# A 16-head attention layer: score tiles of half the queries of two heads instead of all queries of one head

## What was changed

The 128 queries (columns of the stationary tile) of a score matmul were all positions of one head; they are now 64 positions of each of two heads. Queries lie in SBUF in pairs of heads, in the order batch, half of the positions, head, position. The first half of the positions needs own keys 0 to 63 only, and its matmul streams 192 keys instead of 256; its last 64 columns hold the mask alone. The mask is written by two matmuls, of 128 and 64 columns, whose stationary has 64 rows: the 64 x 64 identity twice side by side. The writers and readers of the queries use the new order: ScalarE's copy from PSUM, the rotation on GpSimd and VectorE, the sums of squares (per window eight matmuls of 256 columns in four column groups of the array, where there were four of 512), and the transposes of the probabilities put the positions back in order. Two small VectorE copies at the program's start make the new stationary.

```diff
+        ident2b = sb("ident2b", P, BF16)
...
+        def l1x_pair(w, s_):
+            return wk((w % 2) * 2048 + s_ * 1024, 1024)
...
         def l1x_q(w, hh):
-            return wk((w % 2) * 2048 + hh * G, G)
+            return l1x_pair(w, hh // 2).rearrange("p (b i e k) -> p b i e k", i=2, e=2, k=64)[:, :, :, hh % 2, :]
...
-                t = r3(pool_rot, P)
-                bc = lambda ap, lo, n: ap[lo:lo + n, :].unsqueeze(1).to_broadcast([n, 4, P])
+                t = pool_rot.rearrange("p (b i k) -> p b i k", i=2, k=64)
+                bc = lambda ap, lo, n: r3(ap[lo:lo + n, :], 64).unsqueeze(1).to_broadcast([n, 4, 2, 64])
...
-                            turn(kk, kcos, ksin)
+                            turn(kk.rearrange("p b (i k) -> p b i k", k=64), kcos, ksin)
                         else:
-                            turn(r3(l1x_q(w, what), P), qcos, qsin)
+                            turn(l1x_q(w, what), qcos, qsin)
...
-                        mm(r3(o, D)[:, :, P:D], identb[:, :], r3(causalb[:, 0:2 * P], P), True, True)
+                        nc.tensor.matmul(o[:, P:D], ident2b[0:64, :], causalb[0:64, 0:P], start=True, stop=False, skip_group_check=True)
+                        nc.tensor.matmul(o[:, 2 * D - 64:2 * D], ident2b[0:64, :], causalb[0:64, 0:64], start=False, stop=False, skip_group_check=True)
                         for i in range(2):
-                            ins = nc.tensor.matmul(o[:, i * D:(i + 1) * D], l1x_q(t // 4, 2 * s_ + i)[:, r * P:(r + 1) * P],
-                                                   wk(8192 + (t // 4 % 2) * 1024 + r * D, D), start=False, stop=True, skip_group_check=True)
+                            n = 192 + 64 * i
+                            ins = nc.tensor.matmul(o[:, i * D:i * D + n], l1x_pair(t // 4, s_)[:, r * D + i * P:r * D + (i + 1) * P],
+                                                   wk(8192 + (t // 4 % 2) * 1024 + r * D, n), start=False, stop=True, skip_group_check=True)
...
-                        for h in range(4):
-                            ins = mm(o[32 * h:32 * h + 32, :], cst("ones")[:, 0:32], l1x_sq(1 + h), True, True)
+                        for e in range(2):
+                            for n in range(4):
+                                half = r3(l1x_sq(1 + 2 * (n // 2) + e), P)[:, :, 64 * (n % 2):64 * (n % 2) + 64]
+                                ins = nc.tensor.matmul(r3(o[32 * n:32 * n + 32, :], P)[:, :, 64 * e:64 * e + 64], cst("ones")[:, 0:32],
+                                                       half, start=e == 0, stop=True, skip_group_check=True)
...
-                            ins = nc.tensor.transpose(o[:, j * P:(j + 1) * P],
+                            ins = nc.tensor.transpose(r3(o[:, j // 2 * D:j // 2 * D + D], P)[:, :, j % 2 * 64:j % 2 * 64 + 64],
...
-                        f(l1x_q(w, hh), bank(j), ACT.Copy).then_inc(*act_step())
+                        f(l1x_q(w, hh), bank(j).rearrange("p (b i k) -> p b i k", i=2, k=64), ACT.Copy).then_inc(*act_step())
...
+                for i in range(2):
+                    v.tensor_copy(ident2b[0:64, 64 * i:64 * i + 64], cst("ident", 0, 64)[:, 0:64]).then_inc(*dve_step())
```

More of the change, by code:

```diff
@@ L2446, in rotate @@
                 h = lambda ap, lo: ap[lo:lo + 64]
-                t = r3(rot, P)
-                bc = lambda ap, lo: ap[lo:lo + 64, :].unsqueeze(1).to_broadcast([64, 4, P])
+                t = rot.rearrange("p (b i k) -> p b i k", i=2, k=64)
+                bc = lambda ap, lo: r3(ap[lo:lo + 64, :], 64).unsqueeze(1).to_broadcast([64, 4, 2, 64])
                 v.tensor_tensor(h(t, 0), h(q, 64), bc(sin, 64), ALU.mult).then_inc(*dve_step())
@@ L2451, in rotate @@
                 dve.wait_ge(*dve_last())
-                v.tensor_tensor(q, q, tb(cos), ALU.mult).then_inc(*dve_step())
+                v.tensor_tensor(q, q, r3(cos, 64).unsqueeze(1).to_broadcast([P, 4, 2, 64]), ALU.mult).then_inc(*dve_step())
                 dve.wait_ge(*dve_last())
@@ L2461, in first_turn @@
                     dve.wait_ge(act_to_dve.sem, act_to_dve.next())
-                    rotate(kk, kcos, ksin)
+                    rotate(kk.rearrange("p b (i k) -> p b i k", k=64), kcos, ksin)
                     for hh in range(2):
                         dve.wait_ge(act_to_dve.sem, act_to_dve.next())
-                        rotate(r3(l1x_q(0, hh), P), qcos, qsin)
+                        rotate(l1x_q(0, hh), qcos, qsin)
                 if r == 1:
```

## What the kernel has to compute

```python
q = rms_norm((x @ wq).reshape(B, L, 16, 128), q_norm_w)      # L = 128
k = rms_norm((x @ wk).reshape(B, L, 4, 128), k_norm_w)
k_ctx = rms_norm((h_ctx_kv @ wk_ctx).reshape(B, T, 4, 128), k_norm_w)   # T = 128
q = q * cos + rotate_half(q) * sin
k = k * cos + rotate_half(k) * sin
k_full = jnp.concatenate([k_ctx, k], axis=1)                 # repeated for 4 heads each
causal = jnp.where(j > i, -jnp.inf, 0.0)
mask = jnp.concatenate([jnp.zeros((L, T)), causal], axis=1)
scores = jnp.einsum('blhd,bmhd->bhlm', q, k_full) * scale + mask
probs = jax.nn.softmax(scores, axis=-1)
out = jnp.einsum('bhlm,bmhd->blhd', probs, v_full).reshape(B, L, 2048) @ wo
```

## Where the time went without the edit

| | before |
|---|---|
| median of 3 runs | 1538.31 us (1536.23 to 1540.87) |
| span of the profiled execution | 1538.9 us |
| TensorE matmul busy | 1388.0 us, 90% |
| VectorE busy | 912.7 us, 59% |
| ScalarE busy | 766.8 us, 50% |
| GpSimd busy | 453.6 us, 29% |
| mean granted TensorE clock | 0.957 |
| the score matmuls (L1151) in the chain that ended last | 3% |

### Its profile

How to read it: one execution, slowest core, us unless ns; L and a number is a source line. 1 busy time by engine, 2 the same in 40 slices (tenths; PEclk the granted TensorE clock), 3 DMA queues, 4 the chain that set the end, 5 groups by cost and what they waited for, 6 DMA issues and landing times.

```text
span 1538.9 us, 25724 instructions
## 1 busy us (share of the span) xinstructions
PE 1388.0 (90%) x9822; PEld 880.0 (57%) x9840; DVE 912.7 (59%) x1665; ACT 766.8 (50%) x1847; POOL 453.6 (29%) x400
## 2 busy tenths in 40 slices
PE   7868999999899879999999989988996888888799
PEld 3534565555466545666666764654663545546636
DVE  6694322224578655645555787945787576575632
ACT  3362111111778567777776457448776453362230
POOL 3140000000000268886881000110924235314100
PEclk9888999999999999999999999998998788989989
DMA  8020211001200300000000100020001100000000
GB/s 255 14 96 1 67 49 44 1 0 63 102 2 2 125 0 7 8 8 7 8 8 1 76 23 1 1 82 1 3 2 71 56 0 3 3 1 3 29 1 28
DMA packets 21854, 48.12 MB, mean 31 GB/s; under 512 B 1506, under 2 KB 16995, under 8 KB 20580
## 3 DMA queue, kind: packets, MB, share of 16 engines
q1 hardware_dynamic: 21732, 46.47, 8.7%
HBM read 41.22 MB, written 5.24 MB: 30 GB/s over the span
## 4 chain that ended last, share of the span: by engine, by line
PE 67%; DVE 19%; ACT 6%; issue 4%; POOL 4%; DMA 0%; DVEq 0%; ACTq 0%; POOLq 0%
PE PS L862 48%; PE PS L1092 5%; DVE work L2568 4%; PE PS L1151 3%; PE PS L957 3%; PE PS L1392 2%; ACT work L1697 2%; PE PS L874 2%; PE PS L1189 2%; DVE small L2040 1%; PE PS L1421 1%; DVE work L2186 1%; DVE X L2547 1%; DVE work L2536 1%; POOL work L795 1%
## 5 line engine op out<-in xcount | busy, mean ns | idle before, releaser
L862 PE MATMUL PS<-XT,WB 128*128 128x512 f32 (+1 forms) x688 | 300.0, 594 | 5.1 <-DVE XT L2066 2.8
L862 PEld LDWEIGHTS PS<-XT,WB 128*128 128x128 f32 (+1 forms) x688 | 126.7, 190 | 149.1 <-issue 145.4
L1697 ACT ACTIVATE work<-PS,small 128x128 f32<-128x128 f32 x512 | 137.7, 416 | 45.2 <-DVE small L2371 45.2
L2261 DVE TENSOR_TENSOR work<-PS,work 128x512 f32<-128x512 f32 x48 | 33.1, 691 | 168.4 <-PE PS L862 168.4
L1625 ACT ACTIVATE work<-PS 128x512 f32<-128x512 f32 x48 | 28.7, 597 | 193.6 <-PE PS L862 193.6
L647 POOL TENSOR_SCALAR small<-small 128x4 f32<-128x4 f32 x22 | 5.0, 229 | 405.9 <-DVE small L2043 405.8
L2371 DVE TENSOR_REDUCE small<-PS 128x4 f32<-128x512 f32 x128 | 80.5, 684 | 41.2 <-PE PS L862 39.8
L862 PE MATMUL PS<-XT,WA 128*128 128x512 f32 (+2 forms) x224 | 97.7, 596 | 6.1 <-DVEq L2571 3.7
L2568 DVE SCALAR_TENSOR_TENSOR work<-PS,vec,work 128x508 f32<-128x508 f32 (+2 forms) x108 | 80.2, 742 | 14.4 <-DVE work L2568 7.2
L1092 PE MATMUL PS<-WB,work 128*128 128x256 f32 x384 | 86.9, 379 | 0.5 <-DVE work L2266 0.5
L1092 PEld LDWEIGHTS PS<-WB,work 128*128 128x128 f32 x384 | 72.8, 190 | 18.3 <-issue 7.7
(11 more groups left out here) (375 smaller groups left out, 2893.7 us busy)
## 6 DMA issues: line engine op xcount, KB each, us to landing
WB<-in_l0f SPq DMA_DIRECT2D x8, 768.0 KB, 7.6
WB<-in_l1x SPq DMA_DIRECT2D x1, 6144.0 KB, 18.2
WB<-in_l0f SPq DMA_DIRECT2D x32, 96.0 KB, 7.3
WB<-in_l2f SPq DMA_DIRECT2D x1, 3072.0 KB, 10.5
WA<-in_l3a SPq DMA_DIRECT2D x1, 2624.0 KB, 8.9
WB<-in_l3f SPq DMA_DIRECT2D x1, 2064.0 KB, 7.8
WA<-in_l1f SPq DMA_DIRECT2D x1, 2056.0 KB, 11.2
C<-in_ctx SPq DMA_DIRECT2D x2, 1024.0 KB, 7.0
```

What stands on the lines that cost most here:

```text
L862: mm = lambda o, l, r, s, e: nc.tensor.matmul(o, l, r, start=s, stop=e)
L1697: f(wk(12288 + (u % 8) * G + h * P, P), bank(j)[:, h * P:(h + 1) * P], ACT.Exp, bias=sm(704 + (u % 8) * 4 + h, 1)).then_inc(*act_step(*([j ...
L2261: v.tensor_tensor(l0f_h(m)[:, lo:lo + G], bank(j), l0f_s(m)[:, lo:lo + G], ALU.mult).then_inc(*dve_step(j))
```

## Expected

TensorE was taken to set the pace from 588 to 831 us. A net 0.05 us a tile over 56 tiles, 2.8 us (up to 3.1), against 0.4 us for sums of squares, gave about 2.5 us less: 1535.8 us, range 1531 to 1540.

## On the chip

Change in run time: +0.64%.

The changed kernel takes 1551.05 us (median of 6 runs, 1548.13 to 1553.23) against 1538.01 us for the kernel before (6 runs). The ratio is 1.0064, 95% interval 1.0045 to 1.0083, that is 7 to 13 us slower (the two medians lie 13.0 us apart), where 2.5 us less had been forecast. The profiled execution took 1553.23 us, its span is 1551.4 us.

What follows compares the result with a forecast made beforehand.

Steps and rivals of the forecast that it cites:

- the cost of the mask: Two mask matmuls of 128 and 64 columns plus the fp32 load behind: 0.165 us a score tile, 0.06 more than before.
- The first window: Layer's first four steps, 551 to 588 us: TensorE idles 6.9 of 37 us, so savings there mostly fill idle time.
- The 64 columns left out: Score matmuls: leaving 64 columns out of both passes of one matmul saves 0.109 us a tile, at 0.85 ns a column.
- The split mask: Score tiles: mask as two matmuls with the fp32 load behind the short one, 0.06 us more than the single mask.
- the forecast 0.05 us: Net saving per score tile, columns left out against dearer mask: 2.8 us over 56 tiles, up to 3.1 with all 64.
- The rival: GpSimd's query turns over 64-element pieces a third longer, 182 to 242 us; first window grows about 8; 1544 us; slower 0.09.
- The sums of squares: Four column groups become four quads of half width: 0 to 0.1 us more for each of eight, 0.4 in all.
- all of TensorE's saving: TensorE time saved in 56 of 64 score tiles should reach the end, as TensorE is busy 242.64 of 243 us there.

## Looking back

### Why the prediction was wrong

The prediction was 1535.8 us, 2.5 us less; the kernel became about 10 us slower (ratio 1.0064), outside the range of 1531 to 1540 us.

**Main cause.** The mask's stationary has 64 rows, all other matmuls around it 128. Going over to 64 rows and back costs TensorE 0.21 us in each of the 64 score tiles of the changed kernel, in a stretch that TensorE sets: over the 56 tiles of the stretch 12 us, against 2.7 us that the rest of the change saves there. With 128 rows put back into the changed kernel the tile went from 1.14 to 0.93 us, and the slowdown was gone (ratio to before 1.0005, interval 0.9978 to 1.0033). With 64 rows put into the kernel before, and nothing else, a tile went from 0.97 to 1.28 us and the kernel became 0.92% slower. With the same 64-row matmuls merely grouped, so that there was one changeover in and out for two tiles, the slowdown was gone as well (1.0005, 0.9986 to 1.0024), and the stretch fell from 253.2 to 245.0 us; of these 8.2 us the changeovers saved, one in each of the stretch's 28 steps of two tiles, account for about 6 (0.21 us each), and the rest is one weight load a step that no longer stands behind a short mask (0.08 us each).

The traces give the size of each part. On the way in it is 0.095 us (the wait from the last matmul to the mask is 0.31 us instead of 0.216). On the way out it is about 0.09 us behind the short mask (0.119 instead of 0.028 us), and the first score pass becomes 0.02 us longer (0.267 instead of 0.246). In the kernel before with 64 rows it becomes 0.10 us longer (0.320 instead of 0.216), since its weight load had been hidden there and no longer is; hence 0.31 us a tile there and 0.21 here. The Trainium skill, in "TensorEngine Tiling (Array Packing)", section "Key Properties", states: "Changing tiling mode (not just tile) drains the TensorE". The traces agree: a matmul of the other shape waits 0.09 us longer, and one of the same shape behind it does not.

**The step that failed.** What failed is a term of the sum, the cost of the mask. The prediction counted the new mask pair as 0.05 + 0.115 = 0.165 us, by columns and by the load behind the short one, and took the change of the stationary from 128 to 64 rows as free. In the kernel after, the wait ahead, the pair and what is lost in the first score pass add up to 0.095 + 0.066 + 0.119 + 0.104 = 0.38 us. With 128 rows the pair and the exposed load take 0.056 + 0.028 + 0.083 = 0.167 us, so the price was right for a pair that the kernel did not have. (Its 0.115 us, from 3.68 us for 32 matmuls, holds the modelled end of the last one; from start to start these matmuls are 0.112 us apart, much as the short mask and the load behind it are here, 0.028 + 0.083.) The changeover was also none of the ways to slower that the prediction weighed; it gave slower a chance of 0.09, by way of GpSimd.

The size could have been read from the kernel before. Its sums of squares use column groups of 32 between matmuls of 128 columns: the wait from the last score pass to them is 0.31 us where such a pass takes 0.216, and the second of their two passes takes 0.54 us where the first takes 0.45. Read by what the experiments showed, these are two changeovers of 0.09 us each, though no run changed them. The prediction quoted the 0.45 and the 0.54 and did not ask why they differ.

**What held.** TensorE sets the stretch from the second window on: the tile's growth of 0.167 us in 56 tiles is 9.3 us, and the stretch grew by 8.6; most of the difference is a wait of 0.5 us for ScalarE that vanished. The first window did not move. The 64 columns left out saved 0.10 to 0.11 us a tile, as counted (0.109): with all 256 keys streamed again, at 128 rows, a tile took 1.03 instead of 0.93 us. The split mask cost 0.06 us more than the single one, as counted: with one mask matmul, at 128 rows, a tile took 0.87 us. Without the changeover the tile would have gained the forecast 0.05 us: with 128 rows it is 0.925 against 0.973 us.

**The rival.** That GpSimd would slow down over pieces of 64 elements did not come about. One pass of the rotation took 1.28 us on average, before (first line) and after (second line):

```profile
L700 POOL TENSOR_TENSOR work<-work,small 128x512 f32<-128x512 f32 x37 | 47.4, 1280 | 2.9
L705 POOL TENSOR_TENSOR work<-work,small 128x512 f32<-128x512 f32 x37 | 47.3, 1280 | 2.9
```

The sums of squares, for which 0.4 us in all had been added, kept their time too, 1.0 us a window.

**What the prediction overrated besides.** It let all of TensorE's saving reach the end. With 128 rows the tiles saved 2.7 us in the stretch, and the stretch fell by 1.1: the first scores of four windows came 0.8 us late in all behind GpSimd's rotated keys, and one batch of transposes came 0.9 us later than before behind ScalarE. With one mask matmul and 128 rows the tiles saved 5.9 us, and the stretch fell by 1.1 as well: 2.5 us went to a granted clock of 0.50 in the first 5 us of that one trace, 1.4 to the waits for GpSimd and 1.0 to the one for ScalarE. (These are delays from start to start, somewhat more than the idle time in a profile's list of waits.) GpSimd, busy 183 of 244 us, thus comes to set part of the pace as soon as TensorE gets faster. How much a version without changeovers would gain stays open: the 95% intervals of the three versions with 128 rows and of the grouped one all include 1.

### What to carry to other kernels

Before giving a matmul fewer rows or columns of the array than its neighbours, count the changeovers, not the columns: here each way in and each way out of another shape cost about 0.1 us, and the next weight load was no longer hidden. Padding the short stationary with zero rows removed the cost, and grouping the matmuls of two tiles halved the changeovers and took the slowdown away. In the profile it shows as weight loads that start together with their matmul instead of one matmul ahead.

### What the runs showed of the hardware

- A 64-row bf16 mask between fp32 matmuls of 128 rows costs 0.31 us more than a 128-row one where the mask has 256 columns (1.28 against 0.97 us a tile), and 0.21 us more where it is two matmuls of 128 and 64 columns (1.14 against 0.93), whose short one exposes the load behind it at 128 rows too.
- A 64-row matmul behind another 64-row one costs nothing extra: in the grouped version the first pair of masks is issued in 0.066 and 0.028 us and the second in 0.057 and 0.119, so only the last mask, the one ahead of the 128-row matmuls, takes long.
- The load of the 64-row stationary is not longer than that of the 128-row one (0.09 us recorded against 0.10); what changed is its start, in the same instant as its matmul instead of 0.21 us ahead. The Trainium skill, in "TensorE: Matmul & The Clock Gate", section "LDWEIGHTS (loading the stationary operand)", states that the load goes by columns and not by rows; these records agree.
- A short matmul exposes the fp32 load behind it: after a bf16 matmul of 64 columns, 0.028 us, the next fp32 pass of 192 columns took 0.246 us instead of 0.163. Behind a bf16 matmul of 256 columns, 0.109 us, it took 0.165.
